# Minus beta over the keys' norms on VectorE, GpSimd's triangle ahead of its norms, and masks and last stage put in another order

**Profiler page.** The page is one execution under the profiler, slowest core; times in us unless marked ns, Lnnn a source line. Parts: engine busy times, 40 slices in busy tenths (PEclk is TensorE's granted clock), DMA queues, the critical chain, the costliest instruction groups (busy, mean ns, idle before and its releaser), DMA issues. The chain is left out here.

```text
span 450.4 us, 10650 instructions; the slowest of 8 cores (447.4 to 450.4 us)
## 1 busy us (share of the span) xinstructions
PE 389.6 (86%) x4137; PEld 313.6 (70%) x4137; DVE 334.8 (74%) x809; ACT 215.6 (48%) x513; POOL 141.1 (31%) x221
## 2 busy tenths in 40 slices
PE   5988999896899756988998999999999999977881
PEld 3566677664456525778987898779987998855571
DVE  8389797866996846969688987999699964444465
ACT  4456565554123124853665565645764342333350
POOL 8021311252013064364244545455324020012001
PEclk9899999999799955998699999999999999988896
DMA  5900000001860002010020003000000000000001
GB/s 125 266 13 1 1 0 1 1 1 9 205 180 0 0 2 94 3 28 3 20 100 1 4 6 116 2 4 4 1 1 2 5 1 1 0 2 0 0 2 47
DMA packets 17585, 14.12 MB, mean 31 GB/s; under 512 B 9296, under 2 KB 15744, under 8 KB 17536
## 3 DMA queue, kind: packets, MB, share of 16 engines
q1 hardware_dynamic: 16992, 13.45, 10.9%
q10 hardware_dynamic: 544, 0.00, 0.1%
HBM read 12.91 MB, written 0.54 MB: 30 GB/s over the span
## 5 line engine op out<-in xcount | busy, mean ns | idle before, releaser
L1774 DVE SCALAR_TENSOR_TENSOR gd_YK<-gd_bk,dc_cw,gd_YK 128x511 f32<-128x511 f32 (+2 forms) x48 | 35.5, 743 | 0.8
L511 DVE TENSOR_REDUCE at_nm<-at_psN 128x1 fp32r<-128x512 f32 (+2 forms) x48 | 23.0, 507 | 9.8 <-PE at_psN L579 9.2
L1691 ACT COPY gd_O<-gd_bk 64x128 f32<-64x128 f32 x56 | 13.6, 259 | 29.7 <-PE gd_bk L2378 29.5
L1708 ACT COPY gd_ZS<-gd_bk 128x128 f32<-128x128 f32 x40 | 10.7, 267 | 31.3 <-PE gd_bk L2422 31.1
L2051 DVE SCALAR_TENSOR_TENSOR gd_V<-gd_bk,gd_cneg,gd_VV 64x128 f32<-64x128 f32 x56 | 17.2, 347 | 10.6 <-PE gd_bk L2378 10.2
L2422 PE MATMUL gd_bk<-gd_L,gd_NTb 64*64 64x32 f32 x640 | 23.1, 224 | 1.4 <-DVE gd_L L1829 1.3
L2453 PE MATMUL gd_bk<-gd_U,gd_ZS 64*64 64x32 f32 x640 | 23.5, 226 | 0.0
L2422 PEld LDWEIGHTS gd_bk<-gd_L,gd_NTb 64*64 64x64 f32 x640 | 21.0, 139 | 3.6 <-DVE gd_L L1829 1.9
L1186 POOL TENSOR_TENSOR dc_wlo<-dc_wh,dc_whi 128x512 fp32r<-128x512 f32 x14 | 18.0, 1306 | 17.6 <-ACT dc_whi L1183 15.8
L2453 PEld LDWEIGHTS gd_bk<-gd_U,gd_ZS 64*64 64x64 f32 x640 | 21.8, 143 | 0.0
L2393 PE MATMUL gd_bk<-gd_V,gd_KK 128*128 128x128 f32 x112 | 20.0, 301 | 2.0 <-DVE gd_V L2051 1.0
(11 more groups left out here) (428 smaller groups left out, 1182.1 us busy)
## 6 DMA issues: line engine op xcount, KB each, us to landing
dc_wh<-in_L_attn_W_qkvz SPq DMA_DIRECT2D x4, 1024.0 KB, 6.6
dc_wout<-in_L_attn_W_out SPq DMA_DIRECT2D x1, 1024.0 KB, 12.3
prep<-in_L_ffn_w_fc SPq DMA_DIRECT2D x1, 1024.0 KB, 12.4
prep<-in_L_ffn_w_proj SPq DMA_DIRECT2D x1, 1024.0 KB, 11.7
gd_gb<-gates SPq DMA_DIRECT2D x12, 64.0 KB, 5.3
prep<-in_L_ffn_w_down SPq DMA_DIRECT2D x1, 704.0 KB, 8.9
prep<-in_L_ffn_w_gate SPq DMA_DIRECT2D x1, 640.0 KB, 10.5
prep<-in_L_ffn_w_up SPq DMA_DIRECT2D x1, 640.0 KB, 9.5
```

The source lines that it names most:

```text
L511: done = nc.vector.tensor_reduce(out[:, k, a:a + 1], ps[:, c:c + (k + 1) * P], AX.X, ALU.max)
L1774: nc.vector.scalar_tensor_tensor(out[:, s:W], bank_[:, 0:W - s], cw[:, j, head(f, e), CONVK - 1 - s:CONVK - s], out[:, s:W], ALU.mult, ALU ...
```

**Old kernel.**

- time, median of 3: 453.37 us
- time of the profiled execution: 452.29 us
- its span on the slowest core: 450.4 us (cores 447.4 to 450.4)
- TensorE, VectorE, ScalarE, GpSimd busy: 86%, 74%, 48%, 31%
- granted TensorE clock, 165 to 180 us: 0.50
- granted TensorE clock, 414.1 to 415.7 us, and 416.8 to 418.7 us: 0.50, 1.00

**Task.**

```python
# gated delta rule, chunks of 64 rows, heads of 128 columns
qkvz = x @ W_qkvz;  ba = x @ W_ba            # q, k, v through a convolution of 4 taps and silu
q = q / sqrt(sum(q*q) + 1e-6);  k = k / sqrt(sum(k*k) + 1e-6)
beta = sigmoid(b);  g = -exp(A_log) * softplus(a + dt_bias)   # g is summed within a chunk
tri = tril((k * beta) @ k.T * exp(g_i - g_j), -1)
T = inverse(I + tri)
v_new = T @ (v * beta);  k_cum = T @ (k * beta * exp(g))
for each chunk:                              # S is the state
    v_n = v_i - k_cum_i @ S
    out = (q_i * exp(g_i)) @ S + attn @ v_n
    S = S * exp(g_last) + (k_i * exp(g_last - g_i)).T @ v_n
x = layernorm(x + (rms(out) * norm_weight * silu(z)) @ W_out)
# ternary feed-forward network, hidden size 1024
h = ternary(w_fc) applied to x, + gate * (x @ v.T @ fast_b.T @ u.T)
x = layernorm(x + ternary(w_proj) applied to max(h, 0)**2)
```

**Modification.** It has three parts.

1. In the delta stage VectorE forms cneg itself, behind the second head's sums of squares: it adds the epsilon, takes the reciprocal, and multiplies by -1 and beta. GpSimd no longer adds the epsilon nor forms cneg. It scales the first head's triangle first and raises the sums to the power, with cc and rkinv, behind it.
2. At the start of that stage VectorE copies xT ahead of the masks; four of the six levels of bits for the masks stand behind xlo, two behind the first three operations on the gates.
3. In the last stage the second half of xT is copied by VectorE, and xhi is taken from it; TensorE forms the low-rank product ahead of the first hidden slots, in another bank. qhi and qlo of slot 6 stand ahead of h and sq of slot 7, and the operations of slot 7 are done in two halves of 256 columns, with the last sums of the first two row tiles waiting for the first half only.

```diff
...
 
-                    for e in E2:
-                        pool.wait_ge(ssk_done[e], f + 1)
-                    nc.gpsimd.tensor_scalar(ssk[:, :, :], ssk[:, :, :], EPS, 1.0, ALU.add, ALU.mult).then_inc(rk_step, 1)
-                    pool.wait_ge(rk_step, f * 4 + 1)
+                    pool.wait_ge(k_diag[1], f * 4 + 4)
+                    pool.wait_ge(ng_done, f * 2 + 1)
+                    pool.wait_ge(ui_done[0], f + 1)
+                    triangle_scaled(nc.gpsimd, f, 0).then_inc(nt_done[0], 1)
                     nc.gpsimd.tensor_tensor(rk[:, :, :], ssk[:, :, :], mh8, ALU.pow).then_inc(rk_step, 1)
-                    pool.wait_ge(rk_step, f * 4 + 2)
+                    pool.wait_ge(rk_step, f * 2 + 1)
                     for e in E2:
...
                     nc.gpsimd.tensor_tensor(rkinv[:, :, :], ssk[:, :, :], rk[:, :, :], ALU.mult)
-                    pool.wait_ge(rk_step, f * 4 + 3)
+                    pool.wait_ge(rk_step, f * 2 + 2)
                     for e in E2:
...
                                                        tab[:, BETA_, seq(f) * TPS:(seq(f) + 1) * TPS, head(f, e)], ALU.mult)
-                    last.then_inc(rk_step, 1)
-                    pool.wait_ge(rk_step, f * 4 + 4)
-                    for e in E2:
-                        ge(pool, w_done[e], (f - 1) * RS)
-                    nc.gpsimd.tensor_scalar(cneg[f % 2][:, :, :], cc[:, :, :], -1.0, 0.0, ALU.mult, ALU.add).then_inc(rk_done, 1)
-                    pool.wait_ge(rk_done, f + 1)
-                    pool.wait_ge(ng_done, f * 2 + 1)
-                    pool.wait_ge(ui_done[0], f + 1)
-                    triangle_scaled(nc.gpsimd, f, 0).then_inc(nt_done[0], 1)
+                    last.then_inc(rk_done, 1)
 
...
                     ge(dve, ssq_done[e], f)
-                    squares(chunks(F1[e]), ssk, e, k_diag[e], f + 1, ssk_done[e])
+                    squares(chunks(F1[e]), ssk, e, k_diag[e], f * (4 if e else 1) + 1, ssk_done[e])
+
+                def negative_steps(f):
+
+                    inverse = DG[0][:, 0, 0:2 * TPS].rearrange("p (e t) -> p e t", e=2)
+                    for e in E2:
+                        dve.wait_ge(ssk_done[e], f + 1)
+                    nc.vector.tensor_scalar(ssk[:, :, :], ssk[:, :, :], EPS, None, ALU.add).then_inc(k_diag[1], 1)
+                    dve.wait_ge(k_diag[1], f * 4 + 2)
+                    nc.vector.reciprocal(inverse, ssk[:, :, :]).then_inc(k_diag[1], 1)
+                    dve.wait_ge(k_diag[1], f * 4 + 3)
+                    beta = tab[:, BETA_, seq(f) * TPS:(seq(f) + 1) * TPS, head(f, 0):head(f, 0) + 2].rearrange("p t e -> p e t")
+                    nc.vector.scalar_tensor_tensor(cneg[f % 2][:, :, :], inverse, -1.0, beta, ALU.mult, ALU.mult).then_inc(k_diag[1], 1)
 
...
                 def second_triangle(f):
-                    dve.wait_ge(rk_done, f + 1)
+                    dve.wait_ge(k_diag[1], f * 4 + 4)
                     dve.wait_ge(ng_done, f * 2 + 2)
...
                         key_norms(f, 1)
+                        negative_steps(f)
                     if n == 1:
...
                             key_norms(0, 1)
+                            negative_steps(0)
                         keys_to_inverse(f, 1)
...
 
+                dve.wait_ge(gxt_mm, 2)
+                nc.vector.tensor_copy(xT[:, 1, :], bk[0][1][:, :]).then_inc(gxt_dve, 1)
                 mask(nc.vector.tensor_scalar(jj[:, :], jj[:, :], CK - 1, None, ALU.bitwise_and))
...
                 mask(nc.vector.tensor_scalar(maskc[:, :], later[:, :], -BIG, None, ALU.mult))
-                for l in range(LEVELS):
-                    nc.vector.tensor_scalar(m1[:, l, :], jx[:, :], l, None, ALU.logical_shift_right)
-                    nc.vector.tensor_scalar(m2U[:, l, :], ii[:, :], l, 1, ALU.logical_shift_right, ALU.bitwise_and)
-                    ins = nc.vector.tensor_scalar(m2L[:, l, :], jj[:, :], l, 1, ALU.logical_shift_right, ALU.bitwise_and)
-                mask(ins)
-                dve.wait_ge(gxt_mm, 2)
-                nc.vector.tensor_copy(xT[:, 1, :], bk[0][1][:, :]).then_inc(gxt_dve, 1)
 
...
                     nc.vector.tensor_tensor(xlo[:, c, :], xT[:, c, :], xhi[:, c, :].bitcast(F32), ALU.subtract).then_inc(xlo_done, 1)
+
+                def level_bits(levels):
+                    for l in levels:
+                        nc.vector.tensor_scalar(m1[:, l, :], jx[:, :], l, None, ALU.logical_shift_right)
+                        nc.vector.tensor_scalar(m2U[:, l, :], ii[:, :], l, 1, ALU.logical_shift_right, ALU.bitwise_and)
+                        ins = nc.vector.tensor_scalar(m2L[:, l, :], jj[:, :], l, 1, ALU.logical_shift_right, ALU.bitwise_and)
+                    return ins
+
+                level_bits(range(4))
                 dve.wait_ge(gba_mm, 1)
...
                 link(nc.vector.tensor_tensor(t1[:, :, :], t0[:, :, :], t2[:, :, :], ALU.min))
+                mask(level_bits(range(4, LEVELS)))
                 mask(nc.vector.tensor_scalar(m1[:, :, :], m1[:, :, :], 1, None, ALU.is_equal))
...
         cst = sem("cst")
+        x1_out = sem("x1_out")
         xt_mm, xt_out, xhi_done, xlo_done, t2_mm, t2_out, t2_hi, t2_done = (
...
         last = SLOTS + YLAG
+        HALVES = slice(0, W // 2), slice(W // 2, W)
 
...
             def _(act):
-                for c in range(DC):
-                    act.wait_ge(xt_mm, c + 1)
-                    nc.scalar.copy(xhi[:, c, :], psX[c][:, :]).then_inc(xhi_done, 1)
-                    nc.scalar.copy(xT[:, c, :], psX[c][:, :]).then_inc(xt_out, 1)
+                act.wait_ge(xt_mm, 1)
+                nc.scalar.copy(xT[:, 0, :], psX[0][:, :]).then_inc(xt_out, 1)
+                nc.scalar.copy(xhi[:, 0, :], psX[0][:, :]).then_inc(xhi_done, 1)
+                act.wait_ge(x1_out, 1)
+                nc.scalar.copy(xhi[:, 1, :], xT[:, 1, :]).then_inc(xhi_done, 1)
                 act.wait_ge(t2_mm, 1)
-                nc.scalar.copy(t2f[:, :], psX[0][0:S4, :]).then_inc(t2_out, 1)
+                nc.scalar.copy(t2f[:, :], psY[1][0:S4, :]).then_inc(t2_out, 1)
                 for s in range(last):
                     b, m = divmod(s, M)
-                    if 0 <= s < SLOTS:
+                    if 0 <= s < SLOTS - 1:
                         act.wait_ge(h_mm, s + 1)
...
                         nc.scalar.activation(h[s % 2][:, :], psH[s % 2][:, :], ACT.Copy, scale=scf[:, m:m + 1]).then_inc(h_out, 1)
-                    if 0 <= s - 1 < SLOTS:
+                    if 0 <= s - 1 < SLOTS - 1:
                         act.wait_ge(sq_done, s)
...
                         nc.scalar.copy(qhi[(s - 1) % 3][:, :], sq[(s - 1) % 2][:, :]).then_inc(qhi_done, 1)
+                    if s == SLOTS - 1:
+                        act.wait_ge(h_mm, s + 1)
+                        for cut in HALVES:
+                            nc.scalar.activation(h[s % 2][:, cut], psH[s % 2][:, cut], ACT.Copy, scale=scf[:, m:m + 1]).then_inc(h_out, 1)
+                    if s == SLOTS:
+                        ge(act, y_mm, s - 3)
+                        for i, cut in enumerate(HALVES):
+                            act.wait_ge(sq_done, s + i)
+                            nc.scalar.copy(qhi[(s - 1) % 3][:, cut], sq[(s - 1) % 2][:, cut]).then_inc(qhi_done, 1)
 
...
             def _(dve):
+                dve.wait_ge(xt_mm, DC)
+                nc.vector.tensor_copy(xT[:, 1, :], psX[1][:, :]).then_inc(x1_out, 1)
+                dve.wait_ge(xt_out, 1)
+                dve.wait_ge(x1_out, 1)
                 for c in range(DC):
                     dve.wait_ge(xhi_done, c + 1)
-                    dve.wait_ge(xt_out, c + 1)
                     nc.vector.tensor_tensor(xlo[:, c, :], xT[:, c, :], xhi[:, c, :].bitcast(F32), ALU.subtract).then_inc(xlo_done, 1)
...
                     b, m = divmod(s, M)
-                    if 0 <= s < SLOTS:
+                    if 0 <= s < SLOTS - 1:
                         dve.wait_ge(h_out, s + 1)
...
                                                        ALU.mult).then_inc(sq_done, 1)
-                    if 0 <= s - 1 < SLOTS:
+                    if 0 <= s - 1 < SLOTS - 1:
                         dve.wait_ge(qhi_done, s)
...
                                                 ALU.subtract).then_inc(qlo_done, 1)
+                    if s == SLOTS - 1:
+                        ge(dve, qlo_done, s - 1)
+                        ge(dve, qhi_done, s - 1)
+                        for i, cut in enumerate(HALVES):
+                            dve.wait_ge(h_out, s + 1 + i)
+                            nc.vector.scalar_tensor_tensor(sq[s % 2][:, cut], h[s % 2][:, cut], 0.0, h[s % 2][:, cut], ALU.max,
+                                                           ALU.mult).then_inc(sq_done, 1)
+                    if s == SLOTS:
+                        ge(dve, y_mm, s - 3)
+                        for i, cut in enumerate(HALVES):
+                            dve.wait_ge(qhi_done, s + i)
```

(15 more changed lines are left out.)

**Forecast.** TensorE, busy for 86% of the span, was taken mostly to wait or run at the half clock where the change acts. Terms: -3.2 - 1.0 + 1.0 - 1.3 - 1.4 = -5.9, so 447.5 us, range 444.0 to 450.3.

**After the run.** The edit saved 1.4% of the run time.

The changed kernel takes 446.55 us (median of 4, 444.98 to 448.99) against 453.31 us before (median of 4): 6.8 us less, a ratio of 0.986 (95% interval 0.981 to 0.990). The profiled execution took 448.99 us, the longest of the four. All times and ratios here are of fast executions; in others, of either kernel, the cores of one die show a lower granted clock and take some per cent longer.

The account below looks back on a forecast made before the run.

Parts of the forecast that it names:

- The start of the delta stage: Delta stage start: xT copied ahead of the masks, copy of ba at 173.2 instead of 176.51; minus 3.2 us.
- The first pair's triangle: First pair, delta stage: three VectorE operations of about 0.25 us replace the chain with the power (1.67); minus 1.0 us.
- The recurrence: Three other pairs, bound by VectorE: three operations cost 0.7, the cneg wait returns about 0.4; plus 0.3 each, 1.0 in all.
- The last stage's start: Last stage: low-rank product moves from 416.82 to 414.25, into the half clock, ending near 417.4; 1.3 us earlier.
- The last stage's end: Last stage's end: slot 6's qhi, qlo ahead, slot 7 in halves; first y at 439.2 instead of 440.63, minus 1.4 us.
- The strongest way to slower: Recurrence loses over 2 us in each of three pairs, GpSimd's memsets cancel the start's gain: 455 us; slower given 0.03.
- A rival: Delta stage start, 22-transposes run: busy TensorE alone brings at least half of 6.8 us, time under 450; no chance given.

**Why the prediction was right, with two terms too small and one too large.**

The forecast was 447.5 us, 5.9 less than before; the kernel takes 446.55, 6.8 less. The main cause is the order of VectorE's program at the start of the delta stage. Put alone into the kernel before, that order gave 4.3 us (ratio 0.991, 0.988 to 0.993). The last stage alone gave 2.4 and the reciprocal alone 1.1, each by its ratio. They add up to 7.8, each with an interval of about 1.1 us to either side, so this agrees with the 6.8 of the whole; the median core gained 7.8 in the profiled executions (448.9 to 441.1). The stretches read below add up to 7.0.

- **The start of the delta stage, forecast at 3.2 us, brought 4.0.** The mechanism was right. VectorE had formed all its masks and bits ahead of the copy of xT that TensorE waits for. Now the gate products start 2.8 us after the stage's first transposes instead of 7.5. The copy of ba, on which all later work on the gates hangs, follows after 6.8 instead of 11.1. The forecast had 7.8 for that copy, which is 3.3 and not 3.2 less. It priced the masks at 1.2 us, xlo at 1.5 and the bits at 2.4; they took 0.9, 1.2 and 2.1. Before, the first two mask operations alone took 1.30 and 1.22 us, beside a GpSimd product of 2.49 us; now they start just after it ends and take 0.18 and 0.23. The Trainium skill, page "SBUF — State Buffer", section "SBUF: two separate sides", says that VectorE and GpSimd share one pair of ports as an exclusive lock, for VectorE's operations with two inputs in SBUF (against a GpSimd operation that reads SBUF) and for its two-port fast modes. The four durations agree with it; no run here separates the lock from other causes. With the copy alone moved and all bits left ahead of xlo, VectorE took up the gates after 13.2 us, between 15.4 before and 11.4 with the whole order. So both halves of the new order count up to there. By the first copy of the state the copy alone had brought as much as the whole order (62.5 to 58.9 us at the median with either), so what the bits' place adds to the kernel is not shown.
- **The first pair's triangle, forecast at 1.0, brought 1.6.** With cneg formed by VectorE's reciprocal and nothing else changed, lower_across, TensorE's first work on the triangle, starts 27.2 us after the stage instead of 28.8, and its wait of 1.53 us is gone. The step that was mis-sized is the chain: the forecast set three operations of about 0.25 us against the power's 1.67, but the whole of GpSimd's chain from the epsilon to cneg took 3.0 us, and VectorE's three take 0.62. The first triangle now waits for VectorE's masked product and no longer for cneg. TensorE waits only 0.60 us for the second head's, and GpSimd's scaling took 0.61 us instead of 0.85 now that VectorE no longer scales beside it.
- **The recurrence, forecast to lose 0.3 us in each of three pairs, put at 1.0 in all, loses 0.8.** TensorE's wait for the state, ahead of its product at n = 6, grew by the forecast 0.75 (0.31 to 1.06) in all three pairs. But the period between the first two recurrences stayed at 47.7 us, the next grew from 49.2 to 49.6 and the last from 48.83 to 49.30. With the reciprocal in the first pair only, they went back to 49.06 and 48.83, so the edit in these pairs is the cause. That it is the three small operations in VectorE's queue, and not GpSimd's new order, rests on the wait: it is for VectorE's state, and it grew by just their 0.75 us. The waits show why the three periods differ. The wait for the triangle that goes was 0.87 us in the first period and 0.62 and 0.61 in the others, and in these two a wait of 0.27 for VectorE's V came in behind it. That leaves about nothing for the first period (0.75 less 0.87; 0.0 measured) and a loss of 0.4 for each of the others (0.75 and 0.27 less 0.62; 0.35 and 0.47 measured). So the forecast's even 0.3 was right on the average and in no single period.
- **The last stage's start, forecast at 1.3, brought 1.3, and part of that was luck.** The forecast had the low-rank product start 1.7 us after the stage (414.25), take 3.2 and end 4.9 after it (417.4). On core 0 it starts 2.6 after it, as it waits for VectorE's copy of xT's second half, and ends at 6.2 (5.6 to 6.5 on the eight cores); it takes 3.65 us on every core. Before, it ended at 6.2 too on the core from which the forecast was made, whose half clock was the shortest, and the way to the first product with the low-rank part was 8.4 us there, no longer than now. The seven other cores had the end at 7.6 to 8.0 and that way at 9.8 to 10.1; the gain of 1.3 us, to 8.5, is theirs. The gain is there although the product lies wholly in the half clock now; it starts sooner on all of them, as the hidden products no longer stand ahead of it.
- **The last stage's end, forecast at 1.4, brought 0.9.** This is the term that was too large. The first y was to start 2.4 us after h of the last slot; it starts 2.95 after it (430.37 to 433.32), where it was 3.87 before. A half-size operation takes 0.42 us, but the next engine's follows only 0.51 to 0.61 us after its start, and there are four of them in a row. A full-size one of 0.69 us was followed after 0.72 (436.76 to 437.48), so halving the work saved much less than half of each step.
- **The strongest way to slower did not come.** It had the three new operations cost the recurrence over 2 us in each of three pairs, and GpSimd's memsets take back what the start gives. The recurrence lost 0.8 and not 6 us, and with the memsets beside them the bits took 2.1 us for twelve operations, less than forecast.

A rival would have the clock as the cause: with TensorE's idle time of 5.56 us gone, the full clock might come back sooner. With 22 transposes put into that idle time and nothing moved, one core had 10 us less of half clock on the way to lower_across (6.2 for 16.3), and that way shortened by only 1.8 us, on the others by 0.6 to 1.9. The time was 451.9 us, ratio 0.998 (0.995 to 1.001). And with VectorE's new order alone, cores that had as much half clock on that way as before (16.3 us) still gained 2.2 us. So the clock is not the main cause.

The clock is why the slowest core gained less than the median one. In the profiled execution the half clock lasted until 175.1 us on core 0 and until 185.2 on core 3, with the same program. The table of windows (length, TensorE's busy time and instructions, the same of its weight loads, VectorE, ScalarE and GpSimd, then the granted clock, the DMA share and GB/s), first core 0:

```profile
175.00:180.00 5.00, 4.25 (x48) 3.19 (x47) 4.82 (x10) 3.96 (x12) 2.11 (x4) 0.99 0.02 3
180.00:185.00 5.00, 4.99 (x60) 4.48 (x61) 4.70 (x13) 4.14 (x10) 0.48 (x1) 1.00 0.04 3
```

Then core 3:

```profile
175.00:180.00 5.00, 4.18 (x39) 3.19 (x40) 4.24 (x12) 2.92 (x6) 0.00 (x0) 0.50 0.02 3
180.00:185.00 5.00, 5.00 (x20) 4.09 (x22) 2.96 (x5) 4.95 (x11) 2.58 (x4) 0.50 0.00 0
```

On core 0 the way from the stage's start to lower_across was 23.1 us, on core 3 it was 27.0; before, it was 28.5 to 28.8 on every core. The four executions timed lie between 444.98 and 448.99 us, where the four of before lay within 0.8; but 19 other executions of the kernel before lie between 451.29 and 454.09, so that its times spread much less is not shown. The Trainium skill, page "TensorE: Matmul & The Clock Gate", section "What's actually happening", says that a gate sets the clock by how busy the array has lately been, and passes either half or all of the pulses. The trace shows just these two levels, 1.2 and 2.4 GHz; what made core 3 stay at the lower one for 10 us longer stays open.

**What to carry to other kernels.**

Where one engine runs small preparations ahead of a copy that another engine waits for, look at the order of its program before the size of its operations: 0.69 us of copying held TensorE for 5.56 us, and the new order gave 4 us. A chain taken off a slow engine has to be paid on the fast one, so look at each place for what that engine holds up; in the pairs with a recurrence the same three operations gave back 0.8 of the 1.6 us that they gained in the first. Where a change moves work into a stretch at the half clock, price it at that level, and expect cores and executions to differ by some us. And read the rows of more than one core before a forecast: here the half clock at the start of the last stage was half as long on the slowest core as on the seven others.

**What the runs showed of the hardware that was not expected.**

- With the same program and the same idle time, the half clock that follows the start of the delta stage lasted until 175.1 us on one core and 185.2 on another of one execution, and the way to lower_across took 23.1 us on the one and 27.0 on the other. Before the change all cores lay within 0.4 us of each other in that stretch.
- Filling most of TensorE's idle time did not keep the clock up. It rose at 164 us on core 0 and fell again at 171 for 3.4 us, 6.8 on six of the others, while the first key products ran; ahead of that, from 165 to 170, TensorE had been busy for 2.30 of 5.00 us.
- In a chain from engine to engine a half-size operation of 0.42 us costs 0.51 to 0.61 us, and a full-size one of 0.69 us costs 0.72.
